# Keys of pair 0 from centred weights, image 1 ahead of the tokens, and moved low pieces in a linear-attention and mixture-of-experts kernel

## The chip, the cores and the metric

One Trainium2 chip, all 8 cores. Each core works on one image of the batch with the same program; nothing is exchanged between cores. The metric is the device time in microseconds of the slowest core. Engines: TensorE (PE, with its weight loads PEld), VectorE (DVE), ScalarE (ACT), GpSimd (POOL) and SyncE (SP), which issues the transfers.

## The reference

Input x has the shape (8, 256, 32, 32): per core 1024 tokens of 256 channels. All of it is float32.

```
def ln(v, eps):  return (v - mean(v)) / sqrt(var(v) + eps)     # over the 256 channels
n   = ln(x, 1e-6)
Q   = elu(n wq + bq) + 1;  K = elu(n wk + bk) + 1;  V = (n wv + bv) / L    # 8 heads of 32
KV  = sum over tokens K^T V
Z   = 1 / (Q . sum over tokens K + 1e-6)
x   = x + (Q KV Z L) wo + bo
t   = ln(x, 1e-5)
g   = softmax(t W_gate + b_gate);  thr = sigmoid(t W_thr + b_thr) * 0.25
w   = max(g - thr, 0), divided by its sum (by 1 where that is 0)
out = x + sum over 8 experts e of w_e (t W_exp[e] + b_exp[e])
```

## The kernel before

**Tiles and stages.** The 1024 tokens are 8 tiles of 128, in 4 pairs. The input comes twice: as channels by tokens (`x_in`, "images", 256 KB a pair) for PE's projections, and as tokens by channels (`x_tok`, "tokens") for statistics and residual. In the attention part each pair p goes through: `input_stats` (bn_stats and bn_aggr on DVE), `scale_input` (reciprocal deviation `rstd1` on POOL), `project` on PE into a PSUM bank, `keys_out` (times `rstd1`, plus the bias and 1, on DVE), `keys_exp` (ACT), `keys_map` (min and max on DVE, into `k_o`), `normalise` (normalised tokens `n1`, on ACT, for pair 3 on POOL), and `add_keys` on PE, which accumulates the products of tokens and keys for two halves of channels, c = 1 and then c = 0. Queries go through `project_queries`, `queries_in`, `queries_exp`, `queries_map` likewise, and reuse the bank of the keys of the same pair: `project_queries(p)` waits for `k_set` of p + 1, that is for `keys_map(p)`.

The mean over the channels is taken out by centring the weights: `weight_pairs` adds the two halves of the channels, PE multiplies with a matrix of -1/256 (`weight_means`), and `weights_in` adds the result to the weights. The keys of pair 0 alone are projected from raw weights (`project_first_keys`) and centred afterwards (`key_centres` on ACT, `centre_keys` on DVE). The key and query biases arrive as one row and are spread over the partitions by a matmul (`spread_biases`, `projection_biases`).

After the last `add_keys` come `products_out` (ACT copies the two halves), `sum_keys`, `form_kv`, `mask_kv`, `form_mix` (attention and output weights folded into one matrix, after ACT's `output_weights`), `dot_queries`, the denominators, `scale_queries`, `turn_queries` and `attend`. `form_mix` waits for `k_sum_set`, `kv_set` and `wo_set`. ACT's `key_sums_out` waits for `dot_queries(0)` on DVE.

**Experts.** Each tile t has a step: expert weights are split into a high and a low F32R part (`we_hi` by ACT, `we_lo` as difference), in 8 pieces; `DVE_PIECES` says which low pieces DVE makes, POOL the others. Per tile PE does `gate(t)` and four `experts(t, n)`, of three passes each (high by high, high by low, low by high), into three PSUM banks in turn; DVE (`add`) and ACT (`scale_pair`, `scale_seventh`) take them out, weighted with the gate's result, and POOL adds up. `stack_weights`, `turn_weights_out` and `expert_biases` do the bias term. The eight output transfers go out tile by tile.

**What sets the order.** Each engine has one list of instructions, written out by hand at the end of its block, and waits on semaphores; no planner is there. SP issues all loads in one order at the start (L264 and on): wk, image 0, tokens 0, images 1 to 3, tokens 1, wq, tokens 2, b_og, tokens 3, be, wv, wv_rep, and the experts. Every queue is in order. Lines that the prediction's steps touch: L931 every `product` (projections, attention, gate, experts), L943 and L946 warm-up, L959 weight means, L993 `add_keys`, L999 `sum_keys`, L1006 `form_kv`, L1015 `form_mix`, L1030 `turn_queries`, L1112 `turn_weights_out`, L642 `weights_in`, L658 and L661 statistics, L684 `keys_out`, L689 `keys_map`, L696 and L701 queries, L708 `dot_queries`, L750 `residual`, L756 `mix_low`, L761 `queries_low`; on ACT L461 and L467 output weights, L481 high pieces, L499 and L503 exponentials, L508 `key_sums_out`, L513 `products_out`; on POOL L317 to L322 `scale_input`, L334 `value_weights`, L347 low pieces.

## Time and profile before

| | |
|---|---|
| Median of 3 runs | 92.99 us (92.83 to 103.07) |
| The profiled execution's own time | 93.76 us |
| Its span, slowest core (core 1) | 91.9 us (the eight cores: 89.9 to 91.9) |
| TensorE busy | 86.8 us (94%), 472 instructions |
| VectorE busy | 69.8 us (76%), 229 |
| GpSimd busy | 62.0 us (67%), 125 |
| ScalarE busy | 44.2 us (48%), 131 |
| Data read and written by HBM | 5.62 MB and 1.05 MB |
| Chain that ended last | PE 72%, DVE 8%, DMA 7%, ACT 5% |

The span is from the first to the last instruction of one core; the execution's own time has 1.9 us more around it. A timeline row gives the start in us from the span's start, the busy time in us, the engine, the line of the kernel, the operation, what it writes and reads, the shape and the count; in brackets the idle time of the engine ahead of it, and what ended it. PE's ends are modelled: a float32 matmul shows as two records, and consecutive records overlap, so distances between starts tell more than durations. The chain of waits is followed back from the last instruction, and is given here in order of time.

### The profile page before, as it was taken

The numbers are of one execution on the slowest core, as the hardware profiler recorded it, in microseconds if no ns is written. First come the engines' busy times: TensorE is split into PE (matmuls) and PEld (weight loads), VectorE is DVE, ScalarE is ACT, GpSimd is POOL, SyncE is SP. The second block draws the span as 40 slices with busy tenths as digits, with TensorE's granted clock in tenths as the row PEclk, the third lists the DMA queues.
The fourth block names the chain that finished last, engine by engine and source line by source line (L and its number), as shares of the span: only waits on it lengthen the run. The fifth ranks groups of instructions, "written<-read, shape, count | busy, mean of one in ns | idle before, by whom it ended". The sixth has DMA issues, their size and how long they took to land.

```text
span 91.9 us, 1713 instructions; the slowest of 8 cores (89.9 to 91.9 us)
## 1 busy us (share of the span) xinstructions
PE 86.8 (94%) x472; PEld 75.0 (82%) x472; DVE 69.8 (76%) x229; ACT 44.2 (48%) x131; POOL 62.0 (67%) x125
## 2 busy tenths in 40 slices
PE   6996999999999999999999999999999999999940
PEld 6983888888788888898888898898899899888840
DVE  1116788999859699899797997895885975989860
ACT  4100746779976767541545355246266156353100
POOL 6600638999999999530689998689838549458600
PEclk9999999999999999999999999999999999999997
DMA  1769999896000000000000101002001001001021
GB/s 31 218 149 307 292 305 312 252 325 254 10 7 0 0 0 0 0 4 0 7 0 0 57 0 56 4 0 64 0 0 57 0 0 57 0 0 57 7 61 57
DMA packets 4379, 6.78 MB, mean 74 GB/s; under 512 B 433, under 2 KB 1809, under 8 KB 4370
## 3 DMA queue, kind: packets, MB, share of 16 engines
q1 hardware_dynamic: 4368, 6.67, 23.4%
q8 instruction: 4, 0.07, 0.3%
q14 instruction: 5, 0.04, 0.2%
q10 hardware_dynamic: 2, 0.00, 0.0%
HBM read 5.62 MB, written 1.05 MB: 73 GB/s over the span
## 4 chain that ended last, share of the span: by engine, by line
PE 72%; DVE 8%; DMA 7%; ACT 5%; issue 2%; SPq 1%; DVEq 0%
PE bank L931 63%; DMA x_in<-in_x_cm 7%; ACT we_hi L481 3%; DVE bank L684 2%; DVE acc_last L865 2%; PE bank L1030 2%; PE bank L1057 2%; ACT q_e L503 1%; PE bank L1124 1%; PE bank L1006 1%; PE bank L1015 1%; ACT wo_c L461 1%; DVE bank L696 1%; PE bank L1112 1%; PE bank L999 1%
## 5 line engine op out<-in xcount | busy, mean ns | idle before, releaser
L931 PE MATMUL bank<-we_hi,n_hi 128*128 128x512 f32 (+2 forms) x82 | 22.8, 359 | 0.0
L931 PE MATMUL bank<-we_hi,n_lo 128*128 128x512 f32 (+2 forms) x82 | 21.8, 347 | 0.0
L931 PE MATMUL bank<-we_lo,n_hi 128*128 128x512 f32 (+2 forms) x82 | 21.6, 345 | 0.0
L931 PEld LDWEIGHTS bank<-we_lo,n_hi 128*128 128x128 f32 x82 | 14.2, 188 | 2.1
L931 PEld LDWEIGHTS bank<-we_hi,n_lo 128*128 128x128 f32 x82 | 14.1, 188 | 2.1
L813 DVE SCALAR_TENSOR_TENSOR acc<-bank,w_scale,acc 128x256 f32<-128x256 f32 x28 | 13.5, 481 | 0.8 <-PE bank L931 0.4
L931 PEld LDWEIGHTS bank<-we_hi,n_hi 128*128 128x128 f32 x82 | 13.2, 189 | 1.0
L534 ACT ACTIVATE square<-x 128x256 f32<-128x256 f32 x8 | 3.4, 419 | 12.0 <-DVE x L750 12.0
L347 POOL TENSOR_TENSOR we_lo<-we_raw,we_hi 128x512 fp32r<-128x512 f32 (+1 forms) x6 | 8.9, 1510 | 0.1
L397 POOL TENSOR_TENSOR triple<-bias_sum,x_in 128x256 f32<-128x256 f32 x7 | 5.2, 737 | 5.3 <-ACT x_in L572 5.2
L539 ACT ACTIVATE n_hi<-bank 128x256 fp32r<-128x256 f32 x8 | 3.1, 386 | 9.7 <-PE bank L1057 9.7
L931 PE MATMUL bank<-q_w,x_in 128*128 128x256 f32 x32 | 7.7, 379 | 0.0
L993 PE MATMUL bank<-k_o,n 128*128 128x256 f32 x32 | 7.2, 379 | 0.0
L993 PEld LDWEIGHTS bank<-k_o,n 128*128 128x128 f32 x32 | 6.1, 190 | 0.8
L931 PEld LDWEIGHTS bank<-q_w,x_in 128*128 128x128 f32 x32 | 5.9, 190 | 0.7
L931 PEld LDWEIGHTS bank<-k_w,x_in 128*128 128x128 f32 x24 | 4.5, 190 | 2.1 <-issue 1.5
L931 PE MATMUL bank<-k_w,x_in 128*128 128x256 f32 x24 | 5.4, 382 | 0.7 <-DMA x_in<-in_x_cm 0.7
L385 POOL TENSOR_TENSOR pair_sum<-x_in 128x256 f32<-128x256 f32 x7 | 5.1, 735 | 1.2 <-ACT x_in L555 1.2
L402 POOL TENSOR_TENSOR y<-acc,triple 128x256 f32<-128x256 f32 x7 | 5.2, 736 | 1.0
L317 POOL TENSOR_SCALAR var<-stats 128x2 f32<-128x2 f32 x4 | 0.8, 211 | 7.2 <-DVE stats L661 7.0
L391 POOL TENSOR_TENSOR bias_sum<-pair_sum,x_in 128x256 f32<-128x256 f32 x7 | 5.2, 738 | 0.0
L341 POOL TENSOR_TENSOR x_res<-x_tok,b_og 128x512 f32<-128x512 f32 x4 | 5.1, 1285 | 0.0
(138 smaller groups left out, 193.2 us busy)
## 6 DMA issues: line engine op xcount, KB each, us to landing
we_raw<-in_w_gated SPq DMA_DIRECT2D x3, 512.0 KB, 11.4
x_in<-in_x_cm SPq DMA_DIRECT2D x4, 256.0 KB, 6.9
x_tok<-in_x_tm SPq DMA_DIRECT2D x4, 256.0 KB, 8.3
out_x<-y SPq DMA_DIRECT2D x8, 128.0 KB, 2.0
we_raw<-in_w_gated SPq DMA_DIRECT2D x1, 522.0 KB, 9.9
wkq_t<-in_wk SPq DMA_DIRECT2D x1, 256.0 KB, 2.7
wkq_t<-in_wq SPq DMA_DIRECT2D x1, 256.0 KB, 8.3
wv_t<-in_wv SPq DMA_DIRECT2D x1, 256.0 KB, 8.5
```

Source lines behind the costliest of these rows:

```text
L341: gp.tensor_tensor(x_res[:, pair(p)], x_tok[:, pair(p)], b_o.unsqueeze(1).to_broadcast([P, 2, C]), ALU.add).then_inc(x_res_set, 1)
L347: gp.tensor_tensor(we_lo[:, k, cols], we_raw[:, k, cols], f32(we_hi[:, k, cols]), ALU.subtract).then_inc(we_lo_gp, 1)
L385: gp.tensor_tensor(pair_sum[:, :], scaled[:, t % 2, 0], scaled[:, t % 2, 1], ALU.add).then_inc(pair_set, 1)
L391: gp.tensor_tensor(bias_sum[:, :], pair_sum[:, :], scaled7[:, t % 2], ALU.add).then_inc(bias_sum_set, 1)
L397: gp.tensor_tensor(triple[:, :], bias_sum[:, :], b_term[:, t % 2], ALU.add).then_inc(triple_set, 1)
L402: gp.tensor_tensor(y[:, t], acc[:, t % 2], triple[:, :], ALU.add).then_inc(y_set, 1)
L481: act.activation(we_hi[:, k, padded(GROUPS[g])], we_raw[:, k, padded(GROUPS[g])], ACT.Copy).then_inc(we_hi_set, 1)
L534: act.activation(square[:, :], x2[:, i], ACT.Square, accum_out=power[:, i:i + 1]).then_inc(power_set, 1)
L539: act.activation(flat(n2_hi[:, t % 2]), p_tn[:, 0:C], ACT.Copy).then_inc(n2_hi_set, 1)
L813: dve.scalar_tensor_tensor(acc[:, i], psum, w_scale[:, i, e:e + 1], acc[:, i] if base is None else base, ALU.mult, ALU.add).then_inc(acc_s ...
L931: m = pe.matmul(to, a, b, start=first and n == 0, stop=last and n == len(terms) - 1)
L993: last = pe.matmul(xk_banks[c][:, 0:C], n1[:, t, half(c)], k_o[:, t], start=t == 0, stop=t == TILES - 1)
```

## The change

It does the following, all in one diff:

- The keys of pair 0 are projected like the others, from centred weights, after `weight_means(0)` and `weights_in(0)`. `project_first_keys`, `key_centres`, `centre_keys` and the matrix of ones go.
- The key biases come as a copy for all partitions (128 KB, between images 2 and 3), the query biases in the same transfer as the output and gate biases (265 KB). ACT adds 1 to them (`key_bias`, `query_bias`). `spread_biases` goes.
- SP loads image 1 ahead of the tokens of pair 0; the first ten columns of the gated weights come in a transfer of their own; the expert biases come last.
- GpSimd normalises the tokens of pair 0 and adds the halves of the query weights; ACT computes `input_means`.
- DVE's list: `input_stats(2)` stands behind `keys_out(1)`; the low pieces 6 and 7 are DVE's, ahead of `residual(0)` and `residual(1)`, and GpSimd makes 0 to 5.
- ACT's list: `products_out` is taken apart around `queries_exp(1)`; `key_sums_out` stands ahead of `output_weights`.
- The denominators' inverse of pair 0 goes to a PSUM bank, and `turn_weights_out` becomes an F32R matmul with an F32R identity in place of a float32 transpose.

```diff
 
 GROUPS = [slice(0, GC + 2 * C)] + [slice(GC + 2 * g * C, GC + 2 * (g + 1) * C) for g in (1, 2, 3)]
 PIECES = [(0, 0), (1, 0), (0, 1), (1, 1), (0, 2), (1, 2), (0, 3), (1, 3)]
-DVE_PIECES = (0, 2)
+DVE_PIECES = (6, 7)
 
 
...
 
             load_projection(0, wk)
             load_image(0)
+            load_image(1)
             load_tokens(0)
-            load_image(1)
             load_image(2)
+            sp.dma_start(b_key_in[:, :], b_key).then_inc(ld_b_key, 16)
             load_image(3)
             load_tokens(1)
             load_projection(1, wq)
             load_tokens(2)
-            sp.dma_start(b_og[:, :], b_wide).then_inc(ld_og, 16)
+            sp.dma_start(b_wide_in[:, :], b_wide).then_inc(ld_wide, 16)
             load_tokens(3)
-            sp.dma_start(be_raw[:, :], b_exp).then_inc(ld_be, 16)
+            load_experts(0, slice(0, GC))
+            load_experts(0, slice(GC, GROUPS[0].stop))
             sp.dma_start(wv_t[:, :, :], wv).then_inc(ld_wv, 16)
             sp.dma_start(wv_rep[:, :], wv_last).then_inc(ld_wv_last, 16)
-            load_experts(0)
-            load_experts(1)
+            load_experts(1, GROUPS[1])
             sp.dma_start(wo_raw[:, :, :], wo).then_inc(ld_wo, 16)
-            load_experts(2)
-            load_experts(3)
+            load_experts(2, GROUPS[2])
+            load_experts(3, GROUPS[3])
+            sp.dma_start(be_raw[:, :], b_exp).then_inc(ld_be, 16)
             for t in range(TILES - 1):
...
                              pattern=[[0, P]], channel_multiplier=1).then_inc(const_set, 1)
             gp.wait_ge(const_set, ROW_CONSTS)
+            gp.tensor_copy(ident_r[:, :], ident[:, :]).then_inc(ident_r_set, 1)
 
             def scale_input(p):
                 gp.wait_ge(stats1_set, 2 * p + 2)
@@ -318,15 +315,20 @@
                 gp.wait_ge(var1_set, p + 1)
                 gp.tensor_tensor(rstd1[:, pair(p)], var1[:, pair(p)], neg_half[:, 0:2], ALU.pow).then_inc(rstd1_set, 1)
                 gp.wait_ge(rstd1_set, p + 1)
+
+            def shift_input(p):
                 for t in (2 * p, 2 * p + 1):
                     gp.tensor_scalar(shift1[:, t:t + 1], stats1[:, t, 0:1], rstd1[:, t:t + 1], -1.0,
                                      ALU.mult, ALU.mult).then_inc(shift1_set, 1)
 
             def normalise(p):
-                gp.wait_ge(shift1_set, 2 * p + 2)
                 for t in (2 * p, 2 * p + 1):
-                    gp.tensor_scalar(n1[:, t, 0:C - 1], x_tok[:, t, 0:C - 1], rstd1[:, t:t + 1], shift1[:, t:t + 1],
-                                     ALU.mult, ALU.add).then_inc(n1_gp, 1)
+                    gp.tensor_scalar(n1[:, t, 0:C - 1], x_tok[:, t, 0:C - 1], stats1[:, t, 0:1], rstd1[:, t:t + 1],
+                                     ALU.subtract, ALU.mult).then_inc(n1_gp, 1)
+
+            def weight_pairs(n):
+                gp.wait_ge(ld_w[n], 16)
+                gp.tensor_tensor(w_pair[:, n], wkq_t[:, n, 0], wkq_t[:, n, 1], ALU.add).then_inc(w_pair_gp, 1)
 
             def value_weights():
...
@@ -424,35 +426,42 @@
                     add_pair(s)
 
             scale_input(0)
+            normalise(0)
+            weight_pairs(1)
             scale_input(1)
+            shift_input(1)
+            add_bias(0)
             scale_input(2)
-            add_bias(0)
+            shift_input(2)
             scale_input(3)
             normalise(3)
-            add_bias(1)
             value_weights()
+            experts_low(0)
             experts_low(1)
+            experts_low(2)
+            dot_queries(1)
             experts_low(3)
             experts_low(4)
-            dot_queries(1)
             experts_low(5)
-            experts_low(6)
-            experts_low(7)
+            scale_queries(1)
             scale_tokens(0)
-            scale_queries(1)
             scale_tokens(1)
+            add_bias(1)
             dot_queries(2)
             for s in range(TILES):
                 step(s)
 
         @block.scalar
         def _(act):
-            act.dma_start(b_pad[B_ROW:B_ROW + 1, :], b_rows).then_inc(ld_b, 16)
             act.activation(first_exp[:, :], nc.const_aps.tensor(1.0, [P, 1], F32), ACT.Exp)
 
-            def projection_biases():
-                act.wait_ge(bias_spread, 1)
-                act.activation(b_kq1[:, :], p_bkq[:, :], ACT.Identity, bias=1.0).then_inc(bias_set, 1)
+            def key_bias():
+                act.wait_ge(ld_b_key, 16)
+                act.activation(b_k1[:, :], b_key_in[:, :], ACT.Identity, bias=1.0).then_inc(b_k_set, 1)
+
+            def query_bias():
+                act.wait_ge(ld_wide, 16)
+                act.activation(b_q1[:, :], b_q, ACT.Identity, bias=1.0).then_inc(b_q_set, 1)
 
...
 
             def output_bias():
-                act.wait_ge(ld_og, 16)
+                act.wait_ge(ld_wide, 16)
                 act.activation(bo_copy[:, :], b_o, ACT.Copy, scale=1.0 / C, accum_out=bo_mean[:, :]).then_inc(bo_mean_set, 1)
 
             def biases_high():
@@ -477,18 +486,17 @@
 
             def experts_high(n):
                 k, g = PIECES[n]
-                act.wait_ge(ld_e[g], 16)
+                act.wait_ge(ld_e[g], 32 if g == 0 else 16)
                 act.activation(we_hi[:, k, padded(GROUPS[g])], we_raw[:, k, padded(GROUPS[g])], ACT.Copy).then_inc(we_hi_set, 1)
 
-            def key_centres():
-                act.wait_ge(w_mean_done, 1)
-                for t in range(2):
-                    act.wait_ge(stats1_set, t + 1)
-                    act.activation(k_centre[:, t], p_wmean[:, 0:C], ACT.Copy, scale=stats1[:, t, 0:1]).then_inc(centre_out, 1)
+            def input_means():
+                act.wait_ge(bo_mean_set, 1)
+                act.wait_ge(stats1_set, TILES)
+                act.activation(mean1[:, :], stats1[:, :, 0], ACT.Identity, bias=bo_mean[:, :]).then_inc(mean1_set, 1)
 
             def normalise(p):
-                act.wait_ge(shift1_set, 2 * p + 2)
                 for t in (2 * p, 2 * p + 1):
+                    act.wait_ge(shift1_set, t - 1)
                     act.activation(n1[:, t, 0:C - 1], x_tok[:, t, 0:C - 1], ACT.Identity, bias=shift1[:, t:t + 1],
                                    scale=rstd1[:, t:t + 1]).then_inc(n1_set, 1)
 
@@ -507,10 +515,9 @@
                 act.wait_ge(q_dot_dve, 1)
                 act.activation(k_sum[:, :], p_ksum, ACT.Copy).then_inc(k_sum_set, 1)
 
-            def products_out():
-                for n, c in enumerate((1, 0)):
-                    act.wait_ge(keys_added, n + 1)
-                    act.activation(xk[:, c * C:(c + 1) * C], xk_banks[c][:, 0:C], ACT.Copy).then_inc(xk_set, 1)
+            def products_out(c):
+                act.wait_ge(keys_added, 2 - c)
+                act.activation(xk[:, c * C:(c + 1) * C], xk_banks[c][:, 0:C], ACT.Copy).then_inc(xk_set, 1)
 
             def mix_out():
...
@@ -594,27 +601,28 @@
                 if s == TILES - 1:
                     weights_out(s)
 
-            key_centres()
-            projection_biases()
-            normalise(0)
+            key_bias()
             keys_exp(0)
+            output_bias()
+            query_bias()
+            keys_exp(1)
             normalise(1)
-            output_bias()
-            keys_exp(1)
-            normalise(2)
-            keys_exp(2)
-            keys_exp(3)
-            queries_exp(0)
             experts_high(0)
             experts_high(1)
+            keys_exp(2)
+            normalise(2)
+            keys_exp(3)
+            input_means()
             experts_high(2)
+            queries_exp(0)
             experts_high(3)
+            output_weight_means()
+            products_out(1)
             queries_exp(1)
+            products_out(0)
             experts_high(4)
-            output_weight_means()
-            products_out()
+            key_sums_out()
             output_weights()
-            key_sums_out()
             experts_high(5)
             mix_out()
             experts_high(6)
...
                     dve.bn_aggr(stats1[:, t], sums1[:, t]).then_inc(stats1_set, 1)
 
-            def input_means():
-                dve.wait_ge(bo_mean_set, 1)
-                dve.wait_ge(stats1_set, TILES)
-                dve.tensor_scalar(mean1[:, :], stats1[:, :, 0], bo_mean[:, :], None, ALU.add).then_inc(mean1_set, 1)
-
-            def centre_keys():
-                dve.wait_ge(k_projected, 2)
-                for i in range(2):
-                    dve.wait_ge(centre_out, i + 1)
-                    at = slice(i * C, (i + 1) * C)
-                    dve.scalar_tensor_tensor(k_banks[0][:, at], k_centre[:, i], float(C), k_banks[0][:, at],
-                                             ALU.mult, ALU.add).then_inc(k_centred, 1)
-
             def keys_out(p):
                 if p == 0:
-                    dve.wait_ge(bias_set, 1)
-                    dve.wait_ge(k_centred, 2)
+                    dve.wait_ge(b_k_set, 1)
                 dve.wait_ge(k_projected, 2 * p + 2)
                 dve.wait_ge(rstd1_set, p + 1)
                 for i in range(2):
                     t, at = 2 * p + i, slice(i * C, (i + 1) * C)
-                    dve.scalar_tensor_tensor(k_banks[p][:, at], k_banks[p][:, at], rstd1[:, t:t + 1], b_kq1[:, 0:C],
+                    dve.scalar_tensor_tensor(k_banks[p][:, at], k_banks[p][:, at], rstd1[:, t:t + 1], b_k1[:, :],
                                              ALU.mult, ALU.add).then_inc(k_t_set, 1)
 
...
@@ -879,31 +877,25 @@
                 add_last(7, expert_columns(t, 7), 5, to=y[:, t])
 
             dve.memset(cen_n[:, :], -1.0 / C).then_inc(ones_set, 1)
-            dve.memset(ones[:, :], 1.0).then_inc(ones_set, 1)
             weight_pairs(0)
             weights_in(0)
             input_stats(0)
-            centre_keys()
             keys_out(0)
             input_stats(1)
-            weight_pairs(1)
             keys_map(0)
-            input_stats(2)
             weights_in(1)
             keys_out(1)
+            input_stats(2)
             input_stats(3)
             keys_map(1)
-            input_means()
             keys_out(2)
             keys_out(3)
+            keys_map(2)
             queries_in(0)
-            keys_map(2)
             keys_map(3)
             queries_map(0)
             queries_in(1)
-            experts_low(0)
             queries_map(1)
-            experts_low(2)
             dot_queries(0)
             mask_kv()
             denominator_sums(0)
@@ -912,9 +904,11 @@
             denominator_sums(1)
             queries_in(2)
             invert_denominators(1)
+            experts_low(6)
             residual(0)
             mix_low()
             tokens_low(0)
+            experts_low(7)
             residual(1)
             queries_in(3)
             gate_logits(0)
...
 
-            def spread_biases():
-                pe.wait_ge(ones_set, 2)
-                pe.wait_ge(pad_set, 1)
-                pe.wait_ge(ld_b, 16)
-                pe.matmul(p_bkq[:, :], ones[0:B_ROW + 1, :], b_pad[:, :], start=True, stop=True).then_inc(bias_spread, 1)
-
             def weight_means(n):
                 pe.wait_ge(ones_set, 1)
-                pe.wait_ge(w_pair_set, n + 1)
-                if n == 1:
-                    pe.wait_ge(centre_out, 2)
+                if n == 0:
+                    pe.wait_ge(w_pair_set, 1)
+                else:
+                    pe.wait_ge(w_pair_gp, 1)
+                    pe.wait_ge(w_set_in, K2)
                 pe.matmul(p_wmean[:, 0:C], cen_n[:, :], w_pair[:, n], start=True, stop=True).then_inc(w_mean_done, 1)
 
             def project(t, n, to, signal):
                 p, i = t // 2, t % 2
                 product(to[:, i * C:(i + 1) * C], [(x_in[:, p, k, half(i)], kq_w[n][:, k]) for k in range(K2)]).then_inc(signal, 1)
-
-            def project_first_keys(t):
-                pe.wait_ge(ld_w[0], 16)
-                pe.wait_ge(cm_loaded[0], 16)
-                product(k_banks[0][:, t * C:(t + 1) * C], [(x_in[:, 0, k, half(t)], wkq_t[:, 0, k]) for k in range(K2)]).then_inc(k_projected, 1)
 
             def project_keys(p, tiles=2, at=0):
                 pe.wait_ge(w_set_in, K2)
@@ -983,10 +968,10 @@
             def add_keys(p):
                 if p == 0:
                     pe.wait_ge(const_set, ROW_CONSTS)
-                if p == PAIRS - 1:
-                    pe.wait_ge(n1_gp, 2)
+                if p in (0, PAIRS - 1):
+                    pe.wait_ge(n1_gp, 2 if p == 0 else 4)
                 else:
-                    pe.wait_ge(n1_set, 2 * p + 2)
+                    pe.wait_ge(n1_set, 2 * p)
                 pe.wait_ge(k_set, p + 1)
                 for c in (1, 0):
...
                 if t == 0:
                     pe.wait_ge(q_set, PAIRS)
+                    pe.wait_ge(ident_r_set, 1)
                 if t < TILES - 1:
                     need(pe, b_term_set, t)
-                    pe.transpose(p_be[0:STACK, 0:P], f32(w_stack[:, t % 2]), ident[:, :]).then_inc(w_turned, 1)
+                    pe.matmul(p_be[0:STACK, 0:P], w_stack[:, t % 2], ident_r[:, :], start=True, stop=True).then_inc(w_turned, 1)
                 else:
                     pe.wait_ge(q_turn_lo_set, PAIRS - 1)
-                    pe.transpose(p_tq[0:STACK, 0:P], f32(w_stack[:, t % 2]), ident[:, :]).then_inc(w_turned, 1)
+                    pe.matmul(p_tq[0:STACK, 0:P], w_stack[:, t % 2], ident_r[:, :], start=True, stop=True).then_inc(w_turned, 1)
 
             def expert_biases(t):
                 if t == 0:
...
             warm_up(WARM_UP)
-            project_first_keys(0)
             weight_means(0)
-            project_first_keys(1)
-            spread_biases()
+            project_keys(0)
             project_keys(1)
             project_keys(2)
```

## Rows read from the trace of the kernel before

**Rows 1.** Spans and granted clock of cores 0, 1 and 6.

```profile
core 0: 91.7 us, clock 1.000
...
core 1: 91.9 us, clock 0.994
...
core 6: 89.9 us, clock 0.996
```

**Rows 2.** Chain that ended last, core 1: start us, us, what.

```profile
2.23 6.62 DMA x_in<-in_x_cm
...
23.09 0.68 ACT q_e L503
...
41.64 0.11 PE bank L1112
```

**Rows 3.** TensorE timeline, core 1: start us, us, engine, line, operation, out<-in, shape, count.

```profile
4.73 1.40 PE L931 MATMUL bank<-wkq_t,x_in 128*128 128x256 f32 x4
...
8.98 5.42 PE L931 MATMUL bank<-k_w,x_in 128*128 128x256 f32 x24 [0.70 <-DMA x_in<-in_x_cm]
...
14.24 0.59 PE L959 MATMUL bank<-w_pair,cen_n 128*128 128x256 f32 x2
...
16.40 3.62 PE L931 MATMUL bank<-q_w,x_in 128*128 128x256 f32 x16
...
25.41 0.70 PE L999 MATMUL bank<-xk,last_row 128*128 128x256 f32 x2 [0.21 <-ACT xk L513]
...
27.70 1.03 PE L1015 MATMUL bank<-wo_c,kv 128*128 128x258 f32 x4
...
39.78 0.41 PE L931 MATMUL bank<-mix_hi,q_turn_lo 128*128 128x258 f32 x2
```

**Rows 4.** TensorE timeline, first keys of cores 0 and 5.

```profile
5.99 1.10 PE L931 MATMUL bank<-wkq_t,x_in 128*128 128x256 f32 x4 [1.58 <-DMA x_in<-in_x_cm]
...
4.74 1.91 PE L931 MATMUL bank<-wkq_t,x_in 128*128 128x256 f32 x4
```

**Rows 5.** TensorE timeline, core 6: keys of pair 1.

```profile
7.91 5.34 PE L931 MATMUL bank<-k_w,x_in 128*128 128x256 f32 x24
```

**Rows 6.** VectorE timeline, core 1.

```profile
8.12 0.75 DVE L658 BATCH_NORM_STATS2 sums<-x_tok 128x6 f32<-128x256 f32 x2 [0.77 <-DMA x_tok<-in_x_tm]
...
14.87 0.76 DVE L642 TENSOR_TENSOR q_w<-bank,wkq_t 128x256 f32<-128x256 f32 x2 [0.32 <-PE bank L959]
...
16.33 0.74 DVE L658 BATCH_NORM_STATS2 sums<-x_tok 128x6 f32<-128x256 f32 x2
...
17.20 0.66 DVE L689 SCALAR_TENSOR_TENSOR k_o<-k_e,bank 128x512 f32<-128x512 f32 x1
...
26.21 0.69 DVE L708 TENSOR_TENSOR q_dot<-q_o,bank 128x512 f32<-128x512 f32 x1 [0.95 <-PE bank L999]
...
32.44 1.26 DVE L756 TENSOR_TENSOR mix_lo<-mix,mix_hi 128x516 fp32r<-128x516 f32 x1
...
38.75 0.69 DVE L761 TENSOR_TENSOR q_turn_lo<-bank,q_turn_hi 128x512 fp32r<-128x512 f32 x1 [0.23 <-ACT q_turn_hi L524]
```

**Rows 7.** VectorE timeline, core 0: the sum of the key weights.

```profile
5.29 0.42 DVE L637 TENSOR_TENSOR w_pair<-wkq_t 128x256 f32<-128x256 f32 x1 [4.17 <-DMA wkq_t<-in_wk]
```

**Rows 8.** SyncE timeline, core 1: the issue of the query weights.

```profile
4.11 0.54 SPq L261 DMA_DIRECT2D wkq_t<-in_wq  x1
```

**Rows 9.** DMA issues, core 1: KB, us from issue to landing.

```profile
wkq_t<-in_wq SPq DMA_DIRECT2D x1, 256.0 KB, 8.3
```

**Rows 10.** ScalarE timeline, core 1.

```profile
24.98 0.65 ACT L513 ACTIVATE xk<-bank 128x256 f32<-128x256 f32 x2
...
25.51 0.91 ACT L467 ACTIVATE wo_c<-wo_raw,wo_c 128x256 f32<-128x256 f32 x2
...
26.93 0.39 ACT L508 ACTIVATE k_sum<-bank 128x256 f32<-128x256 f32 x1 [0.51 <-DVE q_dot L708]
```

**Rows 11.** GpSimd timeline, core 1: a sum of 128x256.

```profile
21.53 0.73 POOL L334 TENSOR_TENSOR wv_t<-wv_t,wv_rep 128x256 f32<-128x256 f32 x1
```

62 lines of the change are left out of this document (29 added, 33 removed).

## The prediction

> **What bounds the kernel now.** The span of each core was read first: all eight lie between 89.9 and 91.9 us with a granted clock of 0.994 or more where it is shown [rows 1]. The chain of waits and the busy times come next. The page has TensorE (PE) busy for 86.8 us of 91.9, and in the chain, from about 25 to 86 us, one PE piece follows another. So what moves PE behind 28 us moves the end by as much, and what is off PE there is worth nothing unless it is late. Where PE waits is ahead of that: the chain begins with the transfer of image 1, 6.62 us after its issue [rows 2], and the PE timeline shows the same: idle for 0.70 us, then the keys of pair 1 at 8.98 [rows 3]. That an earlier start can come out at the end is seen between cores: core 6 begins them at 7.91 and is 2.0 us shorter than core 1 [rows 1, 3, 5].
>
> The time is summed against the profiled execution, 93.76 us for a span of 91.9. The median of the runs is 92.99, so the difference found is added to that.
>
> **Start of PE.** Removed: two raw projections ahead and between, the bias product, the two centring operations on VectorE (DVE), the two key centres on ScalarE (ACT). Added: pair 0's keys now need the centred weights. After the warm-up, which ends at 4.73 [rows 3], come the weight means (0.63 from PE's start to DVE's, as 14.24 to 14.87), two sums on DVE (0.76) [rows 3, 6], and 0.05 for the semaphore, so keys of pair 0 at 6.2. Two tiles are 8 records; 16 of the same shape lie between 16.40 and 19.85, so 1.73 [rows 3], and they end at 7.9. Image 1 takes the place of the tokens of pair 0, which land at 8.1 or before [rows 6]. PE's matmuls are slow at first: four records take 1.40 on core 1 where core 0 needs 1.10 [rows 3, 4], so up to 0.3 more. I take 8.15 for the keys of pair 1, 0.8 us earlier than now. They last 5.26 to the second weight means (8.98 to 14.24) [rows 3], so PE is free at 13.4.
>
> On core 0 the key weights land late: their sum starts at 5.29 [rows 7]. From there 0.42 + 0.03 + 0.63 + 0.76 + 0.05 + 1.73 gives 8.9, no earlier than the present 9 us. The slowest core decides, so this weighs.
>
> **The second weight means.** The sum of the query weights moves to GpSimd, behind the scaling and the normalising of pair 0. The weights, issued at 4.11, land 8.3 us later at 12.4 [rows 8, 9]. The wide copy of the key biases, 128 KB, goes ahead of them. Tokens of pair 0 and image 1, each 256 KB, land 0.73 apart (8.12, and 2.23 + 6.62) [rows 2, 6], so 0.4 for it: 12.8. A 128x256 sum on GpSimd takes 0.73 [rows 11]. The means start at 13.6 on core 1, not at 14.24: of the 0.8 us won, 0.2 is lost to this wait. GpSimd's own order lets it: tokens 0 land about 8.9, statistics, scale and two normalisations end near 12.3.
>
> **First new stall: the queries of pair 1.** They wait for keys_map(1), since they reuse its bank. PE gets there 2.16 + 1.73 = 3.89 after the start of the means W (14.24 to 16.40, then eight records) [rows 3]. DVE gets there now by W + 0.63, weights and keys_out(1) (14.87 to 16.33 = 1.46), one pair of statistics (16.33 to 17.20 = 0.87), the map (0.66): W + 3.62 [rows 6]. The change puts statistics of pair 2 behind keys_out(1) instead of ahead of the weights, where DVE was idle or early. That is another 0.87: W + 4.5. PE waits 0.6, whatever W is. Core 1: 13.6 + 4.5 = 18.1, where it is 16.40 + 1.73 = 18.13 now. The whole start gain is gone there. Core 0, W = 8.9 + 5.26 = 14.2: 18.7, so 0.5 later than now.
>
> From here to the products of half 1 (c = 1) of the last keys are 8 + 20 records of 0.216 and 0.17 of latency, 6.2 us: K = 24.3 on core 1. Now PE waits there for ACT, which reaches the copy only at 24.98 [rows 10]; this wait, 0.3 (25.41 against 25.1) [rows 3], goes away.
>
> **Second new stall: the mix.** form_mix waits for the output weights, which ACT now does behind key_sums_out, not ahead of it, and the second query exponential stands behind the copy of half 1. From K: copy 0.3 (half of 0.65), exponential 0.69 [rows 2, 10], DVE's map 0.60 and dot product 0.69 [rows 6], k_sum 0.3 to the next issue, output weights 0.91 [rows 10], five latencies of 0.04: K + 3.65 = 28.0. PE itself would be there at K + 3.0 (0.7 of keys, 0.5 sums, 0.9 values, 0.87 queries). Now it forms the mix at 27.70 [rows 3]. So +0.3 on core 1 and +0.85 on core 0.
>
> **Moved low pieces.** GpSimd keeps six pieces, 0 to 5; DVE gets 6 and 7 at 31 to 35 us instead of 0 and 2 at 23 to 25. Piece 6 lies in DVE's wait for the first attention; piece 7 stands ahead of residual(1) and delays gate and step 0 on DVE by 0.7 plus what it was late. The first victim is q_turn_lo, from 38.75 to 39.44 now, wanted at 39.78 [rows 3, 6]: 0.34 of slack (DVE idle 0.23 before it). With DVE 1.0 late and PE 0.35 late, 0.1 is left as a stall. The price of a piece lies between 0.69 (same width, one operand in PSUM) and 1.26 (mix_lo, both operands in SBUF, beside a low piece of GpSimd) [rows 6]. I take 0.7; the upper end adds 0.5 of stall. The Trainium skill, GPSIMD Engine Reference, Specifications, says that VectorE and GpSimd share SBUF interfaces, with contention for DVE instructions that have two SBUF inputs; by that rule both moved pieces go by the upper end, and the sum would be 0.5 higher.
>
> **Turned weights by F32R matmul.** Eight steps of 0.11 in the chain [rows 2]. Two F32R records of 258 columns take 0.25 (39.78 to 40.03) [rows 3], so 128 columns could take 0.06, 0.4 saved in all; above, 0.12, a loss of 0.1. I take 0: the transpose's 128 columns cost no more than the neighbours' 258. The Trainium skill, TensorE: Matmul & The Clock Gate, LDWEIGHTS, makes a weight load about the columns over 1.2 GHz, 107 ns for the 128 of the load behind; by it the step would stay near 0.11, where a bare stream rate gives the saving.
>
> **At nothing:** denominators and inverse of pair 0 in PSUM (DVE beside PE's queries; uncovered, 0.1 either way), input_means and bias copies on ACT (idle there), b_rows from ACT's queue, later be_raw and its 96 KB, gate columns in a transfer of their own (experts are wanted 8 us after they land), add_bias(1) behind scale_tokens(1) (wanted at 43 us).
>
> **Sum.** Core 1: 0.3 + 0.1 = +0.4; a core with late key weights +0.95, to some 92.7. The slowest core: +0.5 to +0.6, so 92.99 + 0.5 = **93.5 us**.
>
> **The rivals.** *The gain passes*, because DVE's or ACT's order has more slack than the rows of one execution give: 0.8 to 0.9 of start and 0.3 of the wait for ACT, 92.99 - 1.2 = 91.8, down to 91.4 with the turned weights. For it speaks core 6; against, both stalls are chains of W and K alone. *Image 1 lands no earlier* (the change doesn't do what it says): keys of pair 1 at 8.9, every core like core 0: 92.99 + 0.85 + 0.2 = 94.1. Against: the tokens in that place land 0.7 before it. *Slower, by the clock*: PE now idles for 0.8 to 1.0 between the means and the first keys just when its speed rises. Core 5 needs 1.91 for the four records that take 1.10 on core 0, though the granted clock reads 1.00; core 0, idle for 1.58 before, was fast after it [rows 4]. If the idling puts the rise off, the eight records of pair 0 take 3.3, not 1.7, plus the stalls: 93.5 + 1.7 = 95.2. It decides once the keys of pair 1 start behind 9.0.
>
> **How the numbers follow.** The two stalls 0.55 (93.5; its own range 92.8 to 94.3), gain passes 0.24 (91.8), image no earlier 0.13 (94.1), clock 0.08 (95.2). What a measurement here tells from no change is about 2%: under 91.1 or over 94.9. Faster 0.07 (the gain with the turned weights), slower 0.11 (the clock, and the dear pieces on a late core), the same 0.82. The range 91.5 to 94.7 leaves out the clock case and the tails.
>
> **What would show it.** Keys of pair 1 at 8.0 to 8.3; second means at 13.4 to 13.7, released by GpSimd; PE idle about 0.6 for k_o (keys_map(1)) at 17.5 and again 0.6 for wo_c at 27.4; form_mix at 28.0 or behind on most cores; L1112's successor at 0.11. It is wrong if DVE reaches keys_map(1) before PE, if output weights are done by K + 3, or if PE's first keys run at half speed.

## The result, and the profile of the changed kernel

The changed kernel is slower: its executions at full clock took 95.89 and 95.88 us, where those of the kernel before took 92.78 to 92.99. The ratio is 1.030, with a 95% interval of 1.026 to 1.035; the forecast was 93.5 with a range of 91.5 to 94.7. Ratios here leave disturbed executions out: the profile after was taken in one in which cores 0 and 1 were granted 0.84 of the clock, so it is read on cores 2 to 7, and in e6_cent the ratio leaves out nine executions of eleven, eight of them long for the very reason studied below.

The spans of the cores after, to be held against 89.9 to 91.9 of before [rows 1]:

```profile
core 1: 101.1 us, clock 0.836
core 2: 94.2 us, clock 1.000
...
core 4: 92.5 us, clock 1.000
...
core 7: 92.2 us, clock 1.000
```

Where it went can be read on core 4, whose transfers landed as on most cores. PE's timeline of the kernel after, core 4:

```profile
4.44 0.60 PE L949 MATMUL bank<-w_pair,cen_n 128*128 128x256 f32 x2
5.88 7.17 PE L925 MATMUL bank<-k_w,x_in 128*128 128x256 f32 x32 [0.85 <-DVE k_w L650]
13.91 0.67 PE L949 MATMUL bank<-w_pair,cen_n 128*128 128x256 f32 x2 [0.85 <-issue]
...
18.51 1.99 PE L925 MATMUL bank<-q_w,x_in 128*128 128x256 f32 x8 [0.48 <-DVE k_o L683]
...
28.49 1.11 PE L1000 MATMUL bank<-wo_c,kv 128*128 128x258 f32 x4 [0.62 <-ACT wo_c L476]
```

The keys of both pairs now run as one piece from 5.88 and end near 13.1, but the second weight means come only at 13.91, for they are waited on for 0.85. Then come the two stalls of the forecast, 0.48 ahead of the queries of pair 1 and 0.62 ahead of the mix. `form_mix` stands at 28.49, 14.58 behind the means; before it was 27.70 - 14.24 = 13.46 behind them [rows 3]. So on this core the gain of the start, 0.33 against core 1 of before, is turned into a loss of 0.79.

GpSimd's timeline of the same core tells what the means waited for:

```profile
9.77 0.73 POOL L316 TENSOR_TENSOR rstd<-var,neg_half 128x2 f32<-128x2 f32 x1
10.61 2.50 POOL L326 TENSOR_SCALAR n<-x_tok,stats,rstd 128x255 f32<-128x255 f32 x2
13.08 0.72 POOL L331 TENSOR_TENSOR w_pair<-wkq_t 128x256 f32<-128x256 f32 x1
```

It is a chain that begins with the statistics of pair 0, with no idle time between its links; PE's means start 0.1 behind its end. DVE's timeline of that core has its beginning, the reason of the first stall, and the two moved pieces:

```profile
8.44 0.75 DVE L666 BATCH_NORM_STATS2 sums<-x_tok 128x6 f32<-128x256 f32 x2 [2.61 <-DMA x_tok<-in_x_tm]
...
16.94 0.72 DVE L666 BATCH_NORM_STATS2 sums<-x_tok 128x6 f32<-128x256 f32 x2
...
17.80 0.65 DVE L683 SCALAR_TENSOR_TENSOR k_o<-k_e,bank 128x512 f32<-128x512 f32 x1
...
31.66 1.49 DVE L660 TENSOR_TENSOR we_lo<-we_raw,we_hi 128x512 fp32r<-128x512 f32 x1
...
34.87 0.67 DVE L660 TENSOR_TENSOR we_lo<-we_raw,we_hi 128x512 fp32r<-128x512 f32 x1
```

The means start 5.47 behind the statistics. That distance is the same within 0.02 on cores 2 to 5 and 7: statistics at 10.31, 9.14, 8.44, 8.38 and 8.21, means at 15.77, 14.60, 13.91, 13.83 and 13.67. On core 6, with statistics at 7.59, GpSimd is done at 12.95 and PE comes last itself, at 13.70. On core 2, where the tokens came last, the span is 94.2. ACT's timeline of core 4 has the reason of the second stall, the output weights behind the sum of the keys:

```profile
27.17 0.39 ACT L516 ACTIVATE k_sum<-bank 128x256 f32<-128x256 f32 x1 [0.55 <-DVE q_dot L704]
27.45 0.90 ACT L476 ACTIVATE wo_c<-wo_raw,wo_c 128x256 f32<-128x256 f32 x2
```

All this makes 92.1 to 92.5 on four cores and 93.0 and 94.2 on the two with late tokens. It does not make 95.9. The two executions that count have eight spans each, 92.0, 93.7, 93.8, 93.9, 93.8, 92.2, 93.8, 93.7 and 93.9, 92.2, 93.7, 93.8, 91.6, 92.4, 93.9, 93.8: five cores near 92 and eleven at 93.7 to 93.9, with nothing between. What sets those eleven apart had to be found, and no profile of the changed kernel has such a core: its 32 records of keys are short on all eight.

### The profile page after: what moved, and what is told of

It is laid out like the page before. It is cut to its first block, busy times and chain, and to the rows that moved or that the text cites. A ratio compares the mean times of both kernels' runs of the same rounds, so it can differ in the third digit from the quotient of the medians.

```text
span 101.1 us, 1696 instructions; the slowest of 8 cores (92.1 to 101.1 us)
## 1 busy us (share of the span) xinstructions
PE 96.2 (95%) x470; PEld 84.1 (83%) x470; DVE 68.9 (68%) x224; ACT 42.9 (42%) x129; POOL 64.0 (63%) x124
## 3 DMA queue, kind: packets, MB, share of 16 engines
HBM read 5.88 MB, written 1.05 MB: 69 GB/s over the span
## 4 chain that ended last, share of the span: by engine, by line
PE 95%; DVE 1%; issue 1%; DVEq 0%
PE bank L925 73%; PE bank L978 8%; PE bank L940 3%; PE bank L1042 2%; PE bank L1015 2%; PE bank L1000 1%; PE bank L937 1%; PE bank L949 1%; PE bank L1110 1%; PE bank L991 1%; DVE k_w L650 1%; PE bank L984 1%; DVE y L863 0%; PE bank L1098 0%; PE bank L1101 0%
## 5 line engine op out<-in xcount | busy, mean ns | idle before, releaser
L925 PE MATMUL bank<-we_hi,n_hi 128*128 128x512 f32 (+2 forms) x82 | 24.9, 389 | 0.0
L925 PE MATMUL bank<-we_lo,n_hi 128*128 128x512 f32 (+2 forms) x82 | 24.0, 377 | 0.0
L925 PE MATMUL bank<-we_hi,n_lo 128*128 128x512 f32 (+2 forms) x82 | 24.0, 377 | 0.0
L925 PEld LDWEIGHTS bank<-we_lo,n_hi 128*128 128x128 f32 x82 | 16.5, 220 | 2.0
L925 PEld LDWEIGHTS bank<-we_hi,n_lo 128*128 128x128 f32 x82 | 16.4, 219 | 2.0
L925 PEld LDWEIGHTS bank<-we_hi,n_hi 128*128 128x128 f32 x82 | 15.3, 220 | 0.8
L925 PE MATMUL bank<-q_w,x_in 128*128 128x256 f32 x32 | 9.3, 438 | 0.0
L978 PE MATMUL bank<-k_o,n 128*128 128x256 f32 x32 | 8.8, 437 | 0.0
L925 PE MATMUL bank<-k_w,x_in 128*128 128x256 f32 x32 | 7.2, 383 | 0.8 <-DVE k_w L650 0.8
L764 DVE TENSOR_TENSOR n_lo<-bank,n_hi 128x256 fp32r<-128x256 f32 x8 | 3.4, 422 | 2.7 <-ACT n_hi L546 2.6
```

The lines of the kernel that those rows point to most:

```text
L764: dve.tensor_tensor(flat(n2_lo[:, t % 2]), p_tn[:, 0:C], f32(flat(n2_hi[:, t % 2])), ALU.subtract).then_inc(n2_lo_set, 1)
L925: m = pe.matmul(to, a, b, start=first and n == 0, stop=last and n == len(terms) - 1)
L978: last = pe.matmul(xk_banks[c][:, 0:C], n1[:, t, half(c)], k_o[:, t], start=t == 0, stop=t == TILES - 1)
```

## The experiments

### The changed kernel with one part altered: e1_form, e2_stats, e3_out, e4_turn

Theory at this point: the distances on core 4 add up to the loss; each can be taken back by its own edit. **e1_form** gives GpSimd's normalising the other form, multiply then add, with the shifts computed ahead of it:

```diff
-                    gp.tensor_scalar(n1[:, t, 0:C - 1], x_tok[:, t, 0:C - 1], stats1[:, t, 0:1], rstd1[:, t:t + 1],
-                                     ALU.subtract, ALU.mult).then_inc(n1_gp, 1)
+                    gp.wait_ge(shift1_set, t + 1)
+                    gp.tensor_scalar(n1[:, t, 0:C - 1], x_tok[:, t, 0:C - 1], rstd1[:, t:t + 1], shift1[:, t:t + 1],
+                                     ALU.mult, ALU.add).then_inc(n1_gp, 1)
...
             scale_input(0)
+            shift_input(0)
             normalise(0)
```

> The changed kernel with GpSimd's normalisation in the form of before (times rstd, plus shift), with its shifts ahead of it; all else as changed. Theory (the second weight means hang on tokens of pair 0, through GpSimd's subtract-and-multiply form, 2.50 us for two tiles where multiply-and-add took 1.12): tokens' statistics to the second weight means falls from 5.47 to 5.47 - 2.50 + 0.50 + 1.12 = 4.6 us, to PE's own end at the least, and the time by 0.5 to 0.9, to 95.0 to 95.4. Rival (the start is bound elsewhere, the form costs nothing): within 0.2 of the changed kernel's 95.9.

GpSimd's timeline of e1_form, core 4, where the statistics start at 8.69:

```profile
11.34 1.12 POOL L327 TENSOR_SCALAR n<-x_tok,rstd,shift 128x255 f32<-128x255 f32 x2
12.90 0.73 POOL L332 TENSOR_TENSOR w_pair<-wkq_t 128x256 f32<-128x256 f32 x1 [0.45 <-DMA wkq_t<-in_wq]
```

The two tiles take 1.12 instead of 2.50, but the means come at 13.73, only 5.04 behind the statistics instead of 5.47: the sum of the query weights now waits 0.45 for their transfer, the limit that the forecast had named. The ratio to before is 1.024 (1.019 to 1.029), its times 95.67 to 96.08. So 0.4 of the expected 0.9 came in the distance, and in the time none that shows: it is the rival's 95.9 within 0.3, and the slowest cores are still at 93.7 to 94.0.

**e2_stats** puts `input_stats(2)` back ahead of the weights:

```diff
             keys_map(0)
+            input_stats(2)
             weights_in(1)
             keys_out(1)
-            input_stats(2)
```

> The changed kernel with input_stats(2) ahead of weights_in(1), as before. Theory (first new stall: PE waits for keys_map(1) because 0.88 us of statistics stand between): the 0.48 us of idle ahead of the queries of pair 1 go, span and time fall by 0.4 to 0.6, to 95.3 to 95.5. Rival (the time comes back at the next wait, form_mix for ACT's output weights, which does not depend on it): 0.1 or less.

It gave no ratio; the cores at full clock of its profile are at 91.4 to 93.1. Its PE timeline, core 6:

```profile
16.32 3.62 PE L925 MATMUL bank<-q_w,x_in 128*128 128x256 f32 x16
...
22.44 3.72 PE L978 MATMUL bank<-k_o,n 128*128 128x256 f32 x16 [0.77 <-ACT n L500]
```

The queries of pairs 0 and 1 are one piece of 16 records, so the first stall is gone and its cause is confirmed. But PE then waits 0.77 for ACT, which had waited 1.62 for the expert weights ahead of its exponentials. On core 4 the products of half 1 (`sum_keys`, which reads ACT's copy `xk`) come 10.87 behind the means, 0.74 less than after's 11.61 (25.52 - 13.91), and PE then stands 1.26 ahead of L1042 for DVE, which is at piece 6. Over the six cores the mix comes 13.84 to 15.60 behind the means, where it came 14.51 to 14.59 behind them in the kernel after. So the 0.48 of the stall is won and the next waits take it back, on three of the six cores more than was won, as the rival had it.

**e3_out** puts the output weights ahead of the sums again:

```diff
-            key_sums_out()
             output_weights()
+            key_sums_out()
```

> The changed kernel with ACT's output_weights ahead of key_sums_out, as before. Theory (second new stall): PE's idle time of 0.62 ahead of form_mix falls to 0.1, form_mix at the second weight means + 13.9 to 14.1 instead of + 14.58, time down by 0.4 to 0.6. Rival (form_mix then waits for k_sum or kv just as long): 0.1 or less.

PE's timeline of e3_out, core 0 (means at 14.02):

```profile
27.78 1.14 PE L1000 MATMUL bank<-wo_c,kv 128*128 128x258 f32 x4
```

The mix is 13.76 behind the means, with no wait ahead of it (13.76 to 13.84 on seven of the eight cores): 0.8 won, more than the 0.62 of the stall, and the core ends at 92.0. Not all of it lasts. On all eight cores PE now waits 0.3 for DVE at `q_turn_lo`, for piece 7 takes 1.20 here; DVE of core 0 and PE of core 2:

```profile
34.03 1.20 DVE L660 TENSOR_TENSOR we_lo<-we_raw,we_hi 128x512 fp32r<-128x512 f32 x1
...
40.70 0.51 PE L925 MATMUL bank<-mix_hi,q_turn_lo 128*128 128x258 f32 x2 [0.29 <-DVE q_turn_lo L759]
```

From the second means to the end it is 78.0 to 78.2 on those seven cores, and 78.4 to 78.6 in the kernel after: about 0.4 is left, the lower end of what was expected. Its two executions that count took 97.29 and 97.35 all the same, too few for a ratio. In both one core stands out, core 1 at 95.2 and core 3 at 95.4. The profile is of the first of them; PE, core 1:

```profile
7.58 9.79 PE L925 MATMUL bank<-k_w,x_in 128*128 128x256 f32 x32 [0.85 <-DVE k_w L650]
17.21 0.59 PE L949 MATMUL bank<-w_pair,cen_n 128*128 128x256 f32 x2
```

The same 32 records of keys last 9.79 there and not 7.17. On core 3, which ends at 93.4, they last 8.94. This is what sets a core apart.

**e4_turn** brings the float32 transpose back:

```diff
-                    pe.matmul(p_be[0:STACK, 0:P], w_stack[:, t % 2], ident_r[:, :], start=True, stop=True).then_inc(w_turned, 1)
+                    pe.transpose(p_be[0:STACK, 0:P], f32(w_stack[:, t % 2]), ident[:, :]).then_inc(w_turned, 1)
```

> The changed kernel with the float32 transpose of before in turn_weights_out. From gate(0) to the end the changed kernel needs 57.8 us and the kernel before 58.2 (cores of full clock). Theory (the F32R matmul saves 0.055 in each of eight steps): gate(0) to the end 58.2 again, time up by 0.3 to 0.5, to 96.3. Rival (the forecast's: the weight load behind keeps the step at 0.11, the difference lies elsewhere): 0.0 to 0.1.

Its times are 95.73 to 95.89, those of the changed kernel (ratio 1.024, 1.019 to 1.029, to the before of that chip, 93.64). A step of the chain of waits, core 4, first of the kernel after, then of e4_turn:

```profile
49.96 0.06 PE bank L1098
50.02 2.85 PE bank L925 x12
```

```profile
50.40 0.11 PE bank L1098
50.51 2.82 PE bank L925 x12
```

The step itself falls to 0.06, and what stands behind it is 0.03 longer: 2.91 for the two after, 2.93 in e4_turn, and 0.11 + 2.80 = 2.91 in the kernel before on the same core. The saving is a shift between two rows, and the rival's 0.0 to 0.1 came. The profile of e4_turn also has long and short keys side by side. PE's timeline of its cores 0, 3 and 7:

```profile
5.29 0.67 PE L949 MATMUL bank<-w_pair,cen_n 128*128 128x256 f32 x2 [0.87 <-DVE w_pair L645]
6.81 8.86 PE L925 MATMUL bank<-k_w,x_in 128*128 128x256 f32 x32 [0.85 <-DVE k_w L650]
...
5.95 7.47 PE L925 MATMUL bank<-k_w,x_in 128*128 128x256 f32 x32 [0.85 <-DVE k_w L650]
...
4.85 1.19 PE L949 MATMUL bank<-w_pair,cen_n 128*128 128x256 f32 x2
6.89 8.77 PE L925 MATMUL bank<-k_w,x_in 128*128 128x256 f32 x32 [0.85 <-DVE k_w L650]
```

And a table of windows of core 0 (the stretch and its length; busy time and instructions of PE, PEld, DVE, ACT and GpSimd; then the granted clock, the DMA share and GB/s):

```profile
7.00:8.00 1.00, 1.00 (x4) 0.80 (x4) 0.00 (x0) 0.00 (x0) 0.00 (x0) 0.57 0.94 284
8.00:9.00 1.00, 1.00 (x4) 0.82 (x3) 0.97 (x4) 0.00 (x0) 0.00 (x0) 0.50 1.14 257
...
11.00:12.00 1.00, 1.00 (x6) 0.90 (x5) 1.00 (x5) 0.60 (x1) 1.00 (x2) 1.00 0.74 228
```

Cores 0 and 7, with spans of 93.9 and 93.8, need 8.86 and 8.77 for the keys, and core 1, with 93.7, needs 8.88; core 3, with 92.8, needs 7.47. On core 0 the granted clock is 0.57 and 0.50 in the first microseconds of the keys, the lower of TensorE's two levels (1.2 against 2.4 GHz), and six records start between 6.81 and 8.8, 0.4 apart, where they are 0.22 apart later. What PE did ahead of it: the warm-up, 0.87 idle, the means, and 0.85 idle. On core 7 the granted clock reads 1.00 from 7 to 12 us, though each window up to 10 holds three or four records there and six later, so the record of the clock is no proof that the engine was fast. The Trainium skill, TensorE: Matmul & The Clock Gate, section "Seeing it yourself", warns that the clock events of the trace are unreliable, and core 7 agrees.

Over the profiles of all kernels here with 0.85 idle ahead of the first keys, 56 cores, six have long keys: cores 1 and 3 of e3_out, 0, 1 and 7 of e4_turn, and 0 of e12_forms (8.84, span 93.7). Their spans are 93.4 to 95.2, and five of the six read a clock of 1.00 throughout. The four at 8.77 to 8.88 end at 93.7 to 93.9, where the eleven cores of the changed kernel stand. Late tokens too bring a core to 93 or 94 (core 2 of the kernel after), but with no such common value.

### The gap ahead of the first keys: e5_fill

Theory: the 0.85 idle between the means and the first keys puts the rise of PE's speed off, and costs 1.7 us on the cores it meets. Rival: the long keys come from something else in the start (the transfers, the other cores), and filling the gap changes nothing.

```diff
             weight_means(0)
+            for _ in range(3):
+                pe.matmul(p_kv[:, 0:P], f32(varied[:, :]), f32(varied[:, :]), start=True, stop=True)
             project_keys(0)
```

> The changed kernel with three more throwaway 128x128 matmuls between weight_means(0) and project_keys(0), where PE idles for 0.85 to 1 us. Theory (PE's speed rises late, or falls again, on some cores because of that idle time: 32 records of keys take 8.8 to 9.8 us there instead of 7.17, and the slowest of eight cores nearly always is such a one): the long keys go from most cores, time 94.3 to 94.8 instead of 95.9. Rival (the long keys come from elsewhere, or the slowest core is bound by the tokens): 95.5 to 96.2, and the three matmuls cost up to 0.3 on top.

PE's timeline of e5_fill, core 4:

```profile
5.00 0.83 PE L1155 MATMUL bank<-varied 128*128 128x128 f32 x6
6.00 7.17 PE L925 MATMUL bank<-k_w,x_in 128*128 128x256 f32 x32 [0.18 <-DVE k_w L650]
13.63 0.67 PE L949 MATMUL bank<-w_pair,cen_n 128*128 128x256 f32 x2 [0.45 <-issue]
```

Three matmuls whose result is thrown away take the gap to 0.18, and the group of cores at 93.7 to 93.9 is gone: in seven of eight executions the slowest core is at 92.6 to 93.1, in one at 93.6. The ratio falls to 1.012 (1.008 to 1.017), the times are 94.68 to 95.13 and once 95.59. Against the changed kernel that is 1.8 percentage points by the ratios and 0.9 us by the times; the two stood on different chips, whose kernel before takes 92.92 and 93.58, and no run narrows this down. Of the eight times two lie in the theory's 94.3 to 94.8, five 0.1 to 0.3 above it, and one in the rival's 95.5 to 96.2. The theory holds in the main: what the gap does is shown by filling it. Which cores it meets is not: 50 of the 56 had the same gap and short keys, and what decides it stays open. Nor is every long core gone with the gap: single cores of up to 93.6 remain here and in e8_all, in executions without a profile. What is left, a ratio of 1.012, is the ordinary part of the loss, 1.1 us.

### Parts of the change in the kernel before: e6_cent, e7_centfill, e9_turn, e10_img

**e6_cent** has the keys of pair 0 from centred weights and the gap; **e7_centfill** is the same, but the bias product stands in the gap. These are the kernel before otherwise:

```diff
-            project_first_keys(0)
             weight_means(0)
-            project_first_keys(1)
+            project_keys(0)
             spread_biases()
...
# e7_centfill
             weight_means(0)
-            project_first_keys(1)
             spread_biases()
+            project_keys(0)
```

> The kernel before with one part of the change alone: pair 0's keys from centred weights; no key centres, and the bias product behind the keys of pair 0. Transfers and all other orders as before. Theory of PE's speed: the idle time between the first means and the first keys brings the long keys, 1.7 us on some cores, and the slowest core gives 93.8 to 94.8. Rival (this part is free, image 1 still ends the wait at 8.98, the cost lies in GpSimd's chain): 92.7 to 93.2.

> As the kernel with pair 0's keys from centred weights alone, but with the bias product (0.86 us) in the idle time between the first means and the first keys. Theory of PE's speed: nothing is idle there, the long keys are gone, 92.7 to 93.2. Rival (the speed does not hang on this gap): as long as the kernel without the filling, both above or both equal to before.

PE's timelines, core 4, first of e6_cent, then of e7_centfill:

```profile
6.48 1.99 PE L928 MATMUL bank<-k_w,x_in 128*128 128x256 f32 x8 [0.85 <-DVE k_w L641]
...
9.17 5.34 PE L928 MATMUL bank<-k_w,x_in 128*128 128x256 f32 x24
```

```profile
5.70 1.30 PE L949 MATMUL bank<-b_pad,ones 128*128 128x512 f32 x2
6.84 1.91 PE L928 MATMUL bank<-k_w,x_in 128*128 128x256 f32 x8
9.43 5.42 PE L928 MATMUL bank<-k_w,x_in 128*128 128x256 f32 x24 [0.68 <-DMA x_in<-in_x_cm]
```

Same work, same number of instructions, one of them moved by a place. The keys are short in both profiles, for that of e6_cent is of an execution without a slow core; the difference is in the times and spans. With the gap, 8 executions of 11 have one to three cores at 93.0 to 93.8 and take 95.0 to 95.7, one took 100.3, and two take 93.37 and 93.73, with no core over 91.8. With the gap filled, 10 of 11 take 92.91 to 93.71 (slowest core 91.0 to 91.7) and one 94.71 (92.7). So the gap alone makes a kernel that is otherwise level with before 1.9 us slower in most executions (medians 95.3 against 93.4). Expected were 93.8 to 94.8 with the gap and 92.7 to 93.2 without it; the direction came, and both are higher. The two executions that e6_cent's ratio rests on, 0.997 (0.990 to 1.005), are those that the gap spared. e7_centfill has the lowest ratio of the study: 0.9946 of before, 0.9907 to 0.9985, against 93.58. It gains little because on half of its cores the keys of pair 1 still wait for image 1.

In the kernel before itself a core over 93.0 at full clock stands in 2 of its 33 executions on that chip, so its own start rarely costs it this.

**e9_turn** has the F32R turn alone, **e10_img** and its repeat on another chip, **f2_img**, image 1 ahead of pair 0's tokens alone:

```diff
# e9_turn
-                    pe.transpose(p_be[0:STACK, 0:P], f32(w_stack[:, t % 2]), ident[:, :]).then_inc(w_turned, 1)
+                    pe.matmul(p_be[0:STACK, 0:P], w_stack[:, t % 2], ident_r[:, :], start=True, stop=True).then_inc(w_turned, 1)
# e10_img, f2_img
-            load_tokens(0)
             load_image(1)
+            load_tokens(0)
```

> The kernel before with the F32R identity matmul in turn_weights_out alone. Theory (0.055 us saved in each of eight steps of a PE-bound stretch): gate(0) to the end 57.8 us instead of 58.2, ratio 0.995 to 0.997. Rival (the weight load behind holds the step at 0.11): ratio 0.999 to 1.001 and 58.2 as now.

> The kernel before with image 1 loaded ahead of the tokens of pair 0 alone. PE has no work ready earlier than 8.0 to 8.2 (bias product), so keys of pair 1 start at 8.2 to 8.4 and W falls by 0.6. Theory (PE carries the start to the end where no new wait stands in the way): but tokens land 0.7 later, keys_map(0) and the normalised tokens come at 13.9 to 14.4 and take most of it back: ratio 0.996 to 1.000. Rival (the start gain passes in full): 0.993.

> The kernel before with image 1 ahead of pair 0's tokens and nothing else. If the start gain is given back at the queries of pair 1, the time is that of before within 0.3 us, with W 0.5 to 0.8 earlier and the copy of the key sums at W + 12.1. If the gain passes, 0.5 to 0.8 less: 92.2 to 92.5.

e9_turn: 92.69 to 92.82 in four executions where before took 92.88 to 93.17 in six; the ratio is 0.995 (0.988 to 1.002). It may be worth 0.2 us; the comparison does not separate it from nothing, and e4_turn, the same question from the other side, shows nothing.

e10_img: one execution that counts, 93.59, and no ratio. PE's timeline, core 2:

```profile
7.51 5.34 PE L931 MATMUL bank<-k_w,x_in 128*128 128x256 f32 x24
...
25.02 0.70 PE L999 MATMUL bank<-xk,last_row 128*128 128x256 f32 x2 [0.61 <-ACT xk L513]
```

The expected ratio of 0.996 to 1.000 cannot be judged from that, the rows can. The keys of pair 1 start earlier, at 7.51 to 8.53 on the eight cores where before's started at 7.91 to 9.27, and the means at 12.78 to 13.71. But the products of half 1 come 12.24 behind the means where they came 11.17 behind on core 1 of before [rows 3], at 25.02 against 25.41, and wait 0.61 for ACT. The mix stands at 27.10 to 28.17, in before at 26.53 to 27.96: the start gain is given back before the mix, with no other part of the change in the kernel. In f2_img every execution had cores at a granted clock of 0.83 to 0.84, before's on that chip too; there the two are level (1.0005, 0.9969 to 1.004), which says little of the full clock. Two of the four full-speed cores of its profile end late, at 94.3 and 93.9. PE's timeline of f2_img, core 3, shows why:

```profile
12.44 3.69 PE L931 MATMUL bank<-k_w,x_in 128*128 128x256 f32 x16 [2.89 <-DMA x_in<-in_x_cm]
```

Its transfers were late (tokens at 11.71), the means came at 16.26, the span is 94.3. Core 2 of the changed kernel is of this kind. On the four full-speed cores of f2_img the means came at 13.70 to 16.26, not the 0.5 to 0.8 earlier that was expected. Whether the new order of transfers makes such late landings likelier, or the other cores' load does, stays open: no run separates them.

### Repairs together: e8_all, e11_best and f1_best

**e8_all** is the changed kernel with e1_form, e2_stats, e3_out and e5_fill together, the low pieces as before and ACT's high pieces moved out of the way of the exponentials:

```diff
-DVE_PIECES = (6, 7)
+DVE_PIECES = (0, 2)
...
-            experts_high(0)
-            experts_high(1)
...
+            experts_high(0)
+            experts_high(1)
```

> The changed kernel with its found costs undone: GpSimd's multiply-and-add form, statistics of pair 2 ahead of the query weights, output weights ahead of the key sums, low pieces 0 and 2 on DVE as before, keys' exponentials and tokens ahead of the first high pieces on ACT, and three throwaway matmuls in PE's gap. Kept: centred weights, image 1 first, bias copies, the F32R turn. Theory (chain of W with 3.9 to the queries of pair 1, no stall at the mix, F32R turn 0.4): second means at 13.4 to 13.9, span 90.4 to 91.0, time 92.2 to 92.8, at or just under before's 92.9. Rival (DMA order and the late wq hold W at 13.9 and the next wait takes the rest): 93.2 or more.

The ratio is 1.0076 (1.0036 to 1.0116), the median 94.39, so it missed its expectation of 92.2 to 92.8 by over 1.5 us and came as the rival, 93.2 or more: the gains were taken by another wait. PE, core 4 of e8_all:

```profile
27.36 1.14 PE L1003 MATMUL bank<-wo_c,kv 128*128 128x258 f32 x4 [0.55 <-ACT k_sum L519]
```

With the output weights done early, the mix waits for the sum of the keys itself, which goes through `dot_queries(0)`: on this core the mix is 13.7 behind the means at 13.63, on the others up to 14.5. Before's distance of 13.43 to 13.46 is not reached by the changed kernel with any of its repairs.

**e11_best** and its repeat **f1_best** are e7_centfill with image 1 first, the F32R turn, and `keys_exp(0)` ahead of `normalise(0)`.

```diff
             projection_biases()
+            keys_exp(0)
             normalise(0)
-            keys_exp(0)
```

> The kernel before with four parts: pair 0's keys from centred weights with the bias product in PE's gap, image 1 ahead of the tokens, the F32R turn, and ACT's keys_exp(0) ahead of normalise(0). Query weights' sum, statistics, low pieces, output weights stay as before. Theory (parts add up where W stays bound by PE): W at 13.4 to 13.9, 92.3 to 92.8 where before has 93.4 to 93.6, ratio 0.987 to 0.993. Rival (the later tokens take the place of the image): ratio 0.994 to 1.0.

> The kernel before with pair 0's keys from centred weights, the bias product in PE's gap, image 1 ahead of the tokens, the F32R turn, and ACT's exponential of pair 0's keys ahead of its normalising. If only PE's gap made the change slow, this is at 92.4 to 93.1, 0.99 to 1.00 of before, with keys of pair 1 in 5.3 us and no core over 92.0. Rival: image 1 ahead of the tokens makes the tokens of pair 0 late on some core, W is set by them, and it is at 93.5 or more.

e11_best gave no ratio; its cores at full clock end at 89.9 to 91.8, like before's. On the chip of f1_best, the one of f2_img, the ratio is 1.0015 (0.9992 to 1.0039), of executions at the lower clock again, and the two full-speed cores of its profile are at 92.2 and 92.0 with the tokens at 9.61 and 9.46. The gain that was expected of e11_best (a ratio of 0.987 to 0.993) is shown by neither, and at full clock neither rules out one of a few tenths.

### The form of GpSimd's normalising: e12_forms

Theory: on GpSimd it is the subtraction that is slow. Rival: it is the form with the statistics as first operand, or the place of the multiplication. One tile pair is done as multiply, subtract and the other as add, multiply:

```diff
+                    if p == 0:
+                        gp.tensor_scalar(n1[:, t, 0:C - 1], x_tok[:, t, 0:C - 1], rstd1[:, t:t + 1], shift1[:, t:t + 1],
+                                         ALU.mult, ALU.subtract).then_inc(n1_gp, 1)
+                    else:
+                        gp.tensor_scalar(n1[:, t, 0:C - 1], x_tok[:, t, 0:C - 1], shift1[:, t:t + 1], rstd1[:, t:t + 1],
+                                         ALU.add, ALU.mult).then_inc(n1_gp, 1)
```

> One look at GpSimd's tensor_scalar with two columns as operands, 128x255: in the changed kernel pair 0 is normalised by multiply and subtract (shift is mean times rstd), pair 3 by add and multiply (shift is minus the mean). Known so far for two tiles: multiply, add 1.12 us; subtract, multiply 2.50 us. Theory A (subtract is the slow operation): pair 0 about 2.5, pair 3 about 1.1. Theory B (multiply in second place is slow): pair 0 1.1, pair 3 2.5. Theory C (both must be multiply, add in this order): 2.5 for both.

The groups of instructions of e12_forms on GpSimd, core 4 (busy us, ns of one, idle us ahead):

```profile
L331 POOL TENSOR_SCALAR n<-x_tok,rstd,shift 128x255 f32<-128x255 f32 x2 | 2.5, 1254 | 0.0
...
L334 POOL TENSOR_SCALAR n<-x_tok,shift,rstd 128x255 f32<-128x255 f32 x2 | 1.1, 566 | 0.0
```

With the subtraction second a tile takes 1254 ns, as with the subtraction first (2.50 for two in the kernel after), and add with multiply takes 566 in either order (e1_form has 1.12 for two with multiply first). The subtraction is slow.

## Why the prediction was wrong

**The clock rival, chance 0.08: the step that failed.** The working put PE's idle of 0.8 to 1.0 behind the means, saw in core 5 of before that PE can be slow there while the granted clock reads 1.00, and gave the price: 1.7 for the keys, 95.2 in all. Measured were 0.85 of idle, 1.69 more for the 32 records (8.86 against 7.17, e3_out's worst 2.62), and 95.9. What failed is that the term stayed out of the sum and the range, with a chance of 0.08. The argument against it was core 0 of before, which was fast after 1.58 of idle [rows 4]; that is one core in one execution. With eight cores and the slowest deciding, a mishap that meets one core in eight decides about two executions in three. e6_cent shows just that: in the ten of its executions with all cores at full clock 12 of 80 cores were met, and 8 of the ten executions. How often it comes differs: of the cores in such executions 7 of 24 are at 93.5 or more in e4_turn, 8 of 32 in e1_form and 11 of 16 in the changed kernel, and no run says why. e5_fill and e7_centfill took the gap away and with it the loss. The mark given for it, keys of pair 1 starting behind 9.0, was right too: on core 0 of e4_turn the seventh of pair 0's eight records has not begun at 8.8. The rival's 95.2 is 0.7 too low because the 93.5 under it is (below).

**The start of PE.** Forecast: keys of pair 0 at 6.2, PE free at 13.4. Measured on cores 2 to 7 are 5.88 to 6.72, and 13.1 to 13.7 where no transfer came between. Right, as long as the keys are not slow.

**The second weight means.** Forecast at 13.6 on core 1 and 14.2 on core 0, set by the transfer of the query weights and GpSimd's sum. Measured 13.67 to 13.91 on four cores and 14.60 and 15.77 on two. The four look right by luck: on three of them the chain from the tokens, 5.47 long, comes last, and on core 6 PE itself. The mis-sized term is GpSimd's normalising, reckoned at 1.12 for two tiles from the form that GpSimd had used before, and 2.50 with the subtraction that the change brought. e1_form shows what the term was worth, 0.4 of 1.4, since the weights' transfer stands right behind it. And where tokens land late the means are late by as much, which the forecast did not have at all.

**The first new stall.** Forecast 0.6 ahead of the queries of pair 1; measured 0.48, for the `k_o` of `keys_map(1)` as named, with the statistics of pair 2 at 16.94 between. e2_stats removed it. Right, with a size 0.1 lower; that the next wait takes back what its removal gives was not forecast.

**The second new stall.** Forecast 0.6 at the mix, released by the output weights; measured 0.62, released by `wo_c`. Right in place and size. The distance from the means was forecast as 28.0 - 13.6 = 14.4, measured 14.58. e3_out gave 0.8 of it back, and about 0.4 of that at the end.

**Moved low pieces.** Forecast a price between 0.69 and 1.26 and a stall of 0.1 at `q_turn_lo`. Piece 7 took 0.67, piece 6 took 1.49, above the upper end. GpSimd's timeline of the kernel after, core 4, has what ran beside them:

```profile
28.85 3.75 POOL L349 TENSOR_TENSOR we_lo<-we_raw,we_hi 128x512 fp32r<-128x512 f32 x3
32.55 1.51 POOL L362 TENSOR_TENSOR qz<-q_o,z 128x512 f32<-128x512 f32 x1
...
34.75 0.57 POOL L372 TENSOR_TENSOR rstd<-var,neg_half 128x1 f32<-128x1 f32 x1
```

Piece 6, from 31.66 to 33.15, has two operations of 128x512 beside it, piece 7, from 34.87, only one of 128x1. In e3_out piece 7 starts beside `qz` (at 34.03, `qz` from 33.18 to 34.68, on core 0) and takes 1.20. So the width of the instruction does not set its price, and what GpSimd does beside it goes with it. The Trainium skill, GPSIMD Engine Reference, Specifications, speaks of contention between the two for DVE instructions with two SBUF inputs; both pieces have two, and their prices agree with it, piece 7's 0.67 being the case with next to nothing beside it. The stall at `q_turn_lo` is not there in the kernel after and 0.3 in e3_out. From the mix to the first expert products (34.61 on core 4) it is 6.12 now and was 5.80 to 5.89 in the kernel before, so 0.2 to 0.3: a term too small by 0.1 to 0.2, if all of it is the pieces' (e3_out, with the same pieces, has 5.91).

**Turned weights.** Forecast 0, with ends of a gain of 0.4 and a loss of 0.1. From the first expert products to the end it is 57.7 to 57.9 on cores 2 to 7 with the matmul, 57.7 to 57.8 in e4_turn without it, 57.6 to 58.35 in the kernel before. The size is right; the mark given for it, 0.11 for the step that was L1112, is not: the step is 0.06, and 0.03 to 0.05 of the saving is back in the piece behind.

**The sum.** Forecast +0.5 on the slowest core without the clock. e5_fill, which has all of the change but no gap, is at 1.0124, so +1.15. The rows have it behind the means: from the second means to the end it is 78.3 to 78.7 in e5_fill and 76.8 to 77.7 in the kernel before, while the latest means, 14.42 and 14.52, are the same within 0.1. So the stalls and the pieces cost about what was forecast and 0.1 to 0.2 more, and the start gain that should have paid for half of it did not reach the slowest core. In e5_fill the cores at 92.8 to 93.1 are those with statistics at 8.89 to 8.96, against 91.9 to 92.3 with 7.97 to 8.16. Core 1 (92.6, statistics at 7.64, means at 14.17) has the other limit, GpSimd waiting 1.04 for the query weights. The likeliest case, corrected by its terms, would have stood at 94.1, and the range below 94.7 would have held it; what it could not hold was the case that came.

## What to carry to other kernels

Leave no gap between a warm-up of PE and the first real work: put any PE work that has its operands there (here 0.85 us of idle cost 1.9 us in most executions). Judge a gap by the number of cores that can be met by it, since the slowest of eight decides. When a new instruction takes over from an old one on GpSimd, cost it by its own operations and not by the shape alone. And where a step's release moves from one transfer to another (here from the weights to the tokens), the spread of the new transfer's landing over the cores belongs into the sum.

## What the runs showed of the hardware

- With 0.85 us of idle between the weight means and the first keys, six of 56 traced cores had their 32 key records in 8.77 to 9.79 us instead of 7.17, the first of them at half speed; with the gap filled, none of 40 had. The granted clock read 0.50 to 0.57 on one of the six and 1.00 on the five others.
- GpSimd's `tensor_scalar` of 128x255 float32 with two columns as operands takes 1254 ns with a subtraction in either place, and 566 with add and multiply.
- A DVE `tensor_tensor` of 128x512 with both operands in SBUF took 1.49 us beside GpSimd operations of 128x512, and 0.67 us, 3.2 us later on the same core, beside one of 128x1.
- An F32R matmul of 128 columns takes 0.06 in the chain where the float32 transpose took 0.11, and the piece behind it is 0.03 to 0.05 longer; the two together are the same within 0.02.
